# One loop over passes with a late count, x sent straight into the sums, and masks in two transfers: a two-layer relational graph kernel

## What was changed

`acc` no longer begins at zero: SP loads x straight into it ahead of the windows (in a second pass, into a spare place behind it), `add_x` goes, and the DVE waits in each step of layer 0 until x has landed two steps ahead of the window that it adds. All engines enter the loop over passes at once with a count of one, and read the real count at its end; the places and the count are worked out on the DVE in 54 small operations between the first steps of layer 0. Were a window to reach past the x that is loaded, one more pass would be made. The masks of a step come in two transfers of 128 KB; the index loads are issued a step earlier, and the first four steps gather by the index table itself. The DVE's setup is reordered, and the weights of layer 1 (`w1`) are made after the dense stage. Two zero fills of `acc` go. Cut to its core:

```diff
         return (self.turn + self.past * per_pass + (1 - ago)) * each
+
+    def copies(self, each):
+
+        per_pass = (self.total - self.u - 1) // RING
+        return (self.turn + self.past * per_pass) * each
 
...
+
+    DUMP = (NT + WIN - 1) * D
+    ROOM = T * D
...
-        HALF_ACC = NT // 2 * D
+        SETUP_STEPS = 27 + 9 * len(WINDOWS)
+
...
-        def load_passes(eng, kind, layer):
-            count = passes1 if layer else passes
-            return nc.values_load(count[0:1, 0:1], engines=[kind], min_val=1, max_val=-(-NT // WINDOWS[0][1]) + layer,
-                                  skip_runtime_bounds_check_because="a span of node tiles over WIN")
+        MOST_PASSES = -(-NT // WINDOWS[0][1]) + 1
+        def layer_passes(eng, kind, layer, passing):
+
+
+            count = nc.alloc_registers(f"passes{layer}_{eng.engine.value}", engines=[kind])
+            nc.regs_mov(count, 1)
+            with eng.Fori(0, count[kind]) as k:
+                k = k.with_bounds(min_val=0, max_val=MOST_PASSES - 1)
+                eng.wait_ge(layers[layer].start, k + 1)
+                passing(k)
+                eng.wait_ge(ready, 1)
+                eng.reg_load(count[kind], (passes1 if layer else passes0)[0:1, 0:1])
 
...
 
             def x_load(L, s):
+
+                once = s.past < 1
+
+                def to(t):
+                    place = once * ((s.n * T + t) * D) + (1 - once) * (DUMP + s.u * ROOM + t * D)
+                    return place.with_bounds(min_val=0, max_val=DUMP + s.u * ROOM + t * D)
+
+                if s.had(RING):
+                    sp.wait_ge(L.x_in[s.u], s.uses(16, ago=1))
+                    sp.sem_inc(held["sp"], 1)
                 if not s.fixed or s.n < NF // T:
-                    sp.dma_start(x_part[:, s.u],
+                    sp.dma_start(acc[:, bass.ds(to(0), T * D)].rearrange("p (t d) -> p t d", d=D),
                                  x[bass.ds(s.n * (T * P), T * P), :].rearrange("(t p) d -> p t d", p=P)).then_inc(L.x_in[s.u], 16)
                 else:
-                    sp.dma_start(x_part[:, s.u, 0:NF % T],
+                    sp.wait_ge(tail_zero, 1)
+                    sp.dma_start(acc[:, bass.ds(to(0), (NF % T) * D)].rearrange("p (t d) -> p t d", d=D),
                                  x[s.n * T * P:NF * P, :].rearrange("(t p) d -> p t d", p=P)).then_inc(L.x_in[s.u], 16)
-                    sp.dma_start(x_part[0:NR, s.u, NF % T], x[NF * P:N, :]).then_inc(L.x_tail, 16)
+                    sp.dma_start(acc[0:NR, bass.ds(to(NF % T), D)], x[NF * P:N, :]).then_inc(L.x_tail, 16)
...
                 def step(s):
-                    if s.live:
-                        if s.had(RING):
-                            for h in range(2):
-                                sp.wait_ge(L.rows_in[s.u][h], s.uses(8 * T, ago=1))
-                                sp.sem_inc(held["sp"], 1)
-                        sp.dma_start(idx[:, s.u], index[:, bass.ds(s.n * T, T)]).then_inc(L.idx_in[s.u], 16)
+                    i = s.back(-1)
+
+                    if i.live and i.had(RING):
+                        for h in range(2):
+                            sp.wait_ge(L.rows_in[i.u][h], i.uses(8 * T, ago=1))
+                            sp.sem_inc(held["sp"], 1)
+                        sp.dma_start(idx[:, i.u], index[:, bass.ds(i.n * T, T)]).then_inc(L.idx_in[i.u], 16)
                     m = s.back(L.turn_lag)
                     if m.live:
                         if m.had(RING):
                             sp.wait_ge(L.masked_done, m.count(ago=RING))
                             sp.sem_inc(held["sp"], 1)
-                        for p in range(2):
-                            for a2 in range(2):
-                                sp.dma_start(
-                                    mask[a2 * D:a2 * D + D, m.u, p],
-                                    mask_dram[2 * p + a2, bass.ds(m.n * (T * P), T * P)].unsqueeze(0)
-                                    .broadcast_to([D, T * P])).then_inc(L.mask_in[m.u], 16)
+                        by_half = mask_dram.rearrange("(p a) e -> a p e", a=2)
+                        for a2 in range(2):
+                            sp.dma_start(
+                                mask[a2 * D:a2 * D + D, m.u],
+                                by_half[a2, :, bass.ds(m.n * (T * P), T * P)].unsqueeze(0)
...
+            def gathers(L, layer, table, index):
                 def gather(s):
                     if not s.live:
                         return
-                    pool.wait_ge(L.idx_in[s.u], s.uses(16))
+
+                    direct = s.fixed and s.n < RING
+                    if not direct:
+                        pool.wait_ge(L.idx_in[s.u], s.copies(16))
 
                     if s.had(RING):
                         pool.wait_ge(L.twice_done, s.count(ago=RING))
                     pool.sem_inc(held["pool"], 1)
                     for t in range(T):
+                        at = index[:, s.n * T + t:s.n * T + t + 1] if direct else idx[:, s.u, t:t + 1]
                         nc.gpsimd.indirect_dma_start(
                             out=rows[:, s.u, t], out_offset=None, in_=table,
-                            in_offset=bass.IndirectOffsetOnAxis(ap=idx[:, s.u, t:t + 1], axis=0),
+                            in_offset=bass.IndirectOffsetOnAxis(ap=at, axis=0),
                         ).then_inc(L.rows_in[s.u][t // 2], 16)
...
+            dve.wait_ge(layers[0].start, 1)
+
+            dve.wait_ge(src_in, 16)
+            done(dve.tensor_scalar(wide[:], src_i[:], P - 1, None, ALU.bitwise_and))
+            done(dve.tensor_scalar(wide[:], wide[:], NT, None, ALU.mult))
+            done(dve.tensor_scalar(src_h[:], src_i[:], P.bit_length() - 1, None, ALU.arith_shift_right))
+            done(dve.tensor_tensor(src_h[:], src_h[:], wide[:], ALU.add))
...
+            def setup_steps(k):
+
+                had = [0]
+
+                def after(ins):
+                    had[0] += 1
+                    ins.then_inc(c_setup, 1)
+                    dve.wait_ge(c_setup, k * SETUP_STEPS + had[0])
+
+                return after, had
+
+            def make_places(after):
+                dve.wait_ge(span_in, 32)
+                after(dve.tensor_copy(low_f[:], low_i[:]))
+                after(dve.tensor_copy(rel[:], dst_i[:]))
+                after(dve.scalar_tensor_tensor(rel[:], low_f[:], float(-P), rel[:], ALU.mult, ALU.add))
+                after(dve.tensor_scalar(off_f[:], low_f[0:1], float(D), None, ALU.mult))
...
+            def find_early(after):
+
+                after(dve.tensor_scalar(wide[:], iota_i[:, 0:ET], P * WIN - T, None, ALU.bitwise_and))
+                after(dve.tensor_copy(ahead[:], wide[:]))
...
+                after(dve.tensor_tensor(moved_by[:], pass_no[:], early_f[:], ALU.subtract))
+                after(dve.tensor_scalar(at_dump[:], moved_by[:], -0.5, float(DUMP), ALU.is_lt, ALU.mult))
+                after(dve.tensor_scalar(moved_by[:], moved_by[:], 0.0, None, ALU.max))
...
+            def count_passes(after):
+                after(dve.tensor_tensor(wide[0:1], span[0:1, 1], span[0:1, 0], ALU.subtract))
...
+                dve.nop().then_inc(ready, 1)
+
+            between = (make_places, find_early, count_passes)
 
...
+                        dve.wait_ge(L.mask_in[s.u], s.uses(16 * 2))
                         if s.had(2):
...
-                def add_x(s):
-                    dve.wait_ge(L.x_in[s.u], s.uses(16))
-                    if s.fixed and s.n == NF // T:
+                def wait_for_x(s):
+
+                    last = s.fixed and s.n >= LOADED
+                    x_of = Step((QUADS - 1) // RING, (QUADS - 1) % RING, QUADS, s.past) if last else s.back(-X_AHEAD)
+                    dve.wait_ge(L.x_in[x_of.u], x_of.uses(16))
+                    if last:
                         dve.wait_ge(L.x_tail, (s.past + 1) * 16)
-                    before = s.back(X_LAG)
-                    if before.live:
-                        dve.wait_ge(L.added, before.count(each=T))
-                    if s.had(1):
-                        dve.wait_ge(L.x_added, s.count(ago=1))
-                    to = acc[:, bass.ds(s.n * (T * D), T * D)]
-                    dve.scalar_tensor_tensor(to, x_part[:, s.u].rearrange("p t d -> p (t d)"), first_pass[:, 0:1],
-                                             to, ALU.mult, ALU.add).then_inc(L.x_added, 1)
...
                     if lm:
                         split_rest(picked)
                     if lw:
+                        if layer == 0:
+                            wait_for_x(won)
                         add_window(won, 0, at[0])
                     if lm:
                         split_low(picked)
...
+                def passing(k):
+                    if layer == 1:
+                        move(k)
+                    after, had = setup_steps(k)
+                    pipeline(dve, QUADS, L.add_lag, lambda s: step(s, after), k, head=L.head,
```

(137 more changed lines are left out.)

149 lines of the change are left out of this document (66 added, 83 removed).

## The computation

```python
def layer0(feat, weight, src, dst, etypes):      # weight: 16 x 64 x 64
    h_src = feat[src]
    for r in range(16):
        msg = msg + h_src * (etypes == r)[:, None] @ weight[r]
    return segment_sum(msg, dst, 50000)

def layer1(x, src, dst, etypes, weight, w_comp, h_bias, loop_weight):
    W = einsum('rb,bio->rio', w_comp, weight)
    h = segment_sum(einsum('ni,rio->rno', x, W)[etypes, src], dst, n)
    return relu(h + h_bias + x @ loop_weight)

h = maximum(layernorm(x), 0)
x = x + layer0(h, W0, src, dst, edge_type)
h = maximum(layernorm(x), 0)
x = x + layer1(h, src, dst, edge_type, V1, comp1, bias1, loop1)
```

## Baseline

| | before |
|---|---|
| time, median of 3 runs | 1271.17 us (1270.85 to 1272.9) |
| the profiled execution: its time, its span | 1271.76 us, 1270.0 us |
| busy in the span: PE, DVE, ACT, POOL | 87%, 90%, 78%, 67% |
| mean granted clock of TensorE | 0.981 of full speed |
| x loads into `x_part` | 97 of 128.0 KB |
| mask loads | 784 of 64.0 KB, issued on SP |

### Profiler output for the unedited kernel

The page is one execution under the profiler, slowest core; times in us unless marked ns, Lnnn a source line. Parts: engine busy times, 40 slices in busy tenths (PEclk is TensorE's granted clock), DMA queues, the critical chain, the costliest instruction groups (busy, mean ns, idle before and its releaser), DMA issues.

```text
span 1270.0 us, 42881 instructions
## 1 busy us (share of the span) xinstructions
PE 1109.4 (87%) x11073; PEld 958.6 (75%) x11085; DVE 1137.0 (90%) x3196; ACT 989.7 (78%) x3140; POOL 854.7 (67%) x916
## 2 busy tenths in 40 slices
PE   0499999999999999998588689999999999999994
PEld 0387777787878877887477578888888888888884
DVE  6699999999999999999899558888888998889996
ACT  4788888888888888774488557777778888888994
POOL 6777767776766667660577577777777777767750
PEclk9999999999999999999799989999999999999997
DMA  3344444444444444440366533355454555556676
GB/s 91 84 98 102 100 99 96 97 99 95 94 96 92 92 93 93 90 94 14 127 259 250 202 82 78 79 114 126 95 115 114 125 117 121 120 124 139 164 161 148
DMA packets 272231, 145.33 MB, mean 114 GB/s; under 512 B 189361, under 2 KB 240689, under 8 KB 272148
## 3 DMA queue, kind: packets, MB, share of 16 engines
q1 hardware_dynamic: 237172, 116.23, 33.8%
q0 software_dynamic: 25088, 25.74, 12.8%
q10 hardware_dynamic: 9888, 2.41, 0.9%
HBM read 104.55 MB, written 38.89 MB: 113 GB/s over the span
## 4 chain that ended last, share of the span: by engine, by line
DVE 30%; issue 24%; PE 12%; ACT 9%; POOL 9%; DVEq 6%; SPq 5%; DMA 3%; ACTq 0%; POOLq 0%
POOL rows L523 9%; PE ps_y L586 8%; DVE msg L895 6%; DVE acc L944 5%; DVE masked L880 4%; DVE hot L916 3%; ACT twice L715 3%; SPq L435 3%; ACT scratch L697 3%; ACT scratch L682 2%; DVE sums L1079 2%; PE ps_w L602 2%; DVEq L970 2%; DMA rows<-h_dram,idx 1%; PE ps_t L575 1%
## 5 line engine op out<-in xcount | busy, mean ns | idle before, releaser
L586 PE MATMUL ps_y<-w,masked 128*128 128x256 f32 x3136 | 723.6, 384 | 30.8 <-DVE msg L895 28.5
L586 PEld LDWEIGHTS ps_y<-w,masked 128*128 128x128 f32 x3136 | 582.8, 191 | 127.1 <-DVE msg L895 52.1
L523 POOL DMA_INDIRECT rows<-in_x,idx x392 | 383.9, 979 | 170.5 <-issue 126.8
L523 POOL DMA_INDIRECT rows<-h_dram,idx x392 | 379.8, 969 | 133.3 <-issue 126.0
L944 DVE TENSOR_TENSOR acc<-ps_w,acc 128x128 f32 (+2 forms) x784 | 264.3, 337 | 30.3 <-PE ps_w L602 7.8
L880 DVE TENSOR_TENSOR masked<-ps_t,mask 128x512 f32<-128x512 f32 x392 | 267.5, 683 | 21.6 <-PE ps_t L575 19.1
L895 DVE COPY_PREDICATED msg<-sel,ps_y 128x256 f32<-128x256 uint8 x588 | 257.4, 438 | 28.4 <-DVE msg L895 18.8
L602 PE MATMUL ps_w<-msg,hot 128*128 128x64 bf16 x2176 | 214.6, 193 | 8.0 <-DVE acc L944 8.0
L715 ACT ACTIVATE twice<-rows,shift,rstd 128x128 f32<-128x128 f32 x392 | 161.5, 482 | 76.9 <-DVE shift L871 69.8
L602 PE MATMUL ps_w<-low,hot 128*128 128x64 bf16 x2176 | 214.4, 192 | 0.0
L602 PE MATMUL ps_w<-rest,hot 128*128 128x64 bf16 x2176 | 214.3, 193 | 0.0
(11 more groups left out here) (99 smaller groups left out, 1103.8 us busy)
## 6 DMA issues: line engine op xcount, KB each, us to landing
mask<-mask_dram SPq DMA_DIRECT2D x784, 64.0 KB
x_dram<-acc SPq DMA_DIRECT2D x49, 256.0 KB, 2.0
h_dram<-shown SPq DMA_DIRECT2D x49, 256.0 KB, 2.0
x_part<-in_x SPq DMA_DIRECT2D x97, 128.0 KB
dense<-x_dram SPq DMA_DIRECT2D x42, 256.0 KB
out<-dense SPq DMA_DIRECT2D x42, 256.0 KB
rows<-in_x,idx POOLq DMA_INDIRECT x392
rows<-h_dram,idx POOLq DMA_INDIRECT x392
```

Of the source, the lines that this page charges most:

```text
L523: nc.gpsimd.indirect_dma_start(out=rows[:, s.u, t], out_offset=None, in_=table, in_offset=bass.IndirectOffsetOnAxis(ap=idx[:, s.u, t:t + 1 ...
L586: mm = pe.matmul(ps_y[s.u % 2][:, t].rearrange("e b o -> e (b o)"), masked[:, s.u % 2, p, t * P:t * P + P], weights(p), start=(p == 0), st ...
```

## Timing with the edit

Faster: a run takes 3.3% less time than it did.

The kernel after takes 1229.9 us, the median of 4 runs (1227.66 to 1231.09), against 1272.04 us of the kernel before in the same series. The ratio is 0.9665 (95% interval 0.9653 to 0.9677): 42 us, 3.3% less. The profiled execution took 1227.66 us, its span is 1225.9 us.

What follows compares the result with a forecast made beforehand. The prediction took layer 0 as bound by the DVE and the gathers running close together, layer 1 by the gathers, then TensorE. It summed 1271 - 29 - 10 - 3 + 1 = 1230 us, 8 times in 10 between 1212 and 1248.

Steps and rivals of the forecast that it cites:

- layer 0's steps: Layer 0's DVE steps without the addition of x: 8, 15 and 6 us saved, 29 us in all.
- all behind layer 0: After layer 0: 3 us less from earlier indices and fewer mask issues, about 1 us more for reading the count.
- The addition costs the DVE 0.39 us a step.: DVE, layer 0: removing the addition of x takes off 0.39 us a step, from its start to the next instruction's.
- In the first forty steps the gathers become the limit.: Layer 0, first forty steps: gathers at 5.21 us a step become the limit; about 0.2 us a step returns, 8 us.
- the later steps: Layer 0: next forty steps go from 5.64 to 5.25 us, 15 us; last eighteen perhaps 0.35 us each, 6 us.
- Earlier indices and half as many mask issues help layer 1 by 3 us.: Layer 1: earlier indices and half as many mask issues on SP take some waits for `idx`, 3 us.
- Setup: 10 us net.: Start: `w1` moved later, gathers some 6 us sooner, about 17 us of small operations partly hidden; 10 us net gain.
- The 1 us for reading the count at each loop's end: End of each loop over passes: reading the real count costs about 1 us.
- The way to the other side: Gathers hold layer 0's pace, x arrives late, 17 us of small operations stand against 11 saved: about 1277 us; slower, chance 0.04.

## Review

### Why the prediction was right, and where its steps were not

The forecast was 1230 us, and 1229.9 were measured. So close a hit is luck: four terms were off, and their errors cancelled. Between the profiled executions, 44 us apart, layer 0's steps gave 23.6 us where 29 were forecast, the start 13.5 where 10 were, and all behind layer 0 7.1 where 2 were.

**The cause.** Layer 0 was bound by the DVE in all its steps, with the gathers level with it in the first forty, and the queue of SyncE (SP), which issues the loads, ran just behind. The kernel before with x loaded straight into the sums, without the DVE's addition and the two zero fills, gave 22 us (1249.4), about 4 of them by an earlier start. Issuing the masks in two transfers alone gave 8.4 (1263.4). Both gave 36 (1235.9), 5 more than their sum: on top of x the masks took 8.4 us off layer 0's first eighty steps, and alone they took nothing off them. The rest, 6 us, goes with layer 0's earlier start.

**The addition costs the DVE 0.39 us a step.** Mis-sized: 0.26 us came back. The subtraction behind it waits for the result of the choose ahead, so it starts 0.47 us after the choose even with nothing between them; the addition had filled part of that wait (0.73 us apart before). An operation of the same size put back at this place cost 22 us; put where the DVE runs back to back it cost 43. The Trainium skill (VectorE: DVE Perf Modes, The DRAIN you can't avoid) tells of eight copies in a row that took the same time with a semaphore after each as with one after the last, so that the semaphore cost nothing extra there. For this pair the trace does not agree: an instruction that waits for the choose by a semaphore starts 0.47 us after it, one that does not 0.33 us after it. The measurement decides here. The section also calls such a read after write unsafe without a semaphore or an instruction in between; no run here shows that.

**In the first forty steps the gathers become the limit.** Near in size (8 us forecast, 9.3 measured), but the limit did not pass to them. A DVE operation added to the kernel after cost 0.41 us in each of those steps, all the time that it held the engine, so the DVE had no slack behind the gathers. With 0.39 us less its step would have fallen to 5.0 us, below the gathers' 5.2; with what really came back it stopped at 5.18, level with them. The gathers had next to no slack either: with x straight into the sums and two mask transfers in the kernel before, the trace shows no wait of theirs from 100 to 250 us but for their own issues, at 5.16 us a step. So a still shorter DVE step would have gained little there, though no run tried one. For the later steps the forecast was 15 and 6 us, and 11.0 and 3.3 were measured: 23.6 us over layer 0 in place of 29, by the mis-sized 0.39.

**Earlier indices and half as many mask issues help layer 1 by 3 us.** The step that was missed by most. It gave SP no part in layer 0's pace. With four transfers put back the kernel took 1250.3 us, 20 more, where the same sum would have allowed 3: SP's turn, 5.6 us on average, then paces layer 0, whose DVE would step in 5.2 and later 5.5, and 10.6 us go in its first eighty steps; the rest goes in layer 1 and behind it. Before the change this hardly showed, since the DVE's own step took 5.4 and later 5.7; SP's own waits, its slack, were 14.3 us in 400. With x's addition gone from the kernel before and four transfers kept, SP had no such wait left. The four issues also held back layer 1, whose gathers took 7.1 us less with the masks alone. The Trainium skill (Perfetto Trace Analysis, What "DMA-bound" means) names such a case: the issuing engine's track is solid with DMA slices, which are not data movement. The trace agrees in part: with four transfers put back the DMA engines were busy for a share of 0.44 from 100 to 500 us, while SP waited for nobody; but its DMA slices covered only 0.61 of that time, and its own register and semaphore steps between them the rest.

**Setup: 10 us net.** The first window addition came 13.5 us sooner. The forecast had the gathers begin some 6 us sooner than at 26.5 us; they began at 11.0, 15.5 us sooner. The weights of layer 1 moved alone brought the first addition 4.2 us forward and gave 3.5 us, not the 11 that their work held the DVE, since the gathers began no sooner. The zero fills, which the forecast did not price, went with 4.0 us of it: while GpSimd filled `acc`, an instruction of the DVE took 2.8 us in place of 0.17. With the count put ahead of the loop the gathers began at 32.5 us in place of 11.0 and the kernel took 16 us more. So the start was set by when the gathers may begin, more than by the DVE's work ahead of it.

**Small terms.** Earlier indices and gathers straight from the table were worth 4.5 us (1234.4 without them): 5.2 at the start of layer 0 and 3.0 in layer 1, read from one profiled execution each, which are 9.4 us apart where the medians are 4.5, so the two parts are rough. The 1 us for reading the count at each loop's end was not tried by itself. The way to the other side, small operations that stand in full with no gain against them, did not come about.

What stays open: with four transfers put back, 5 of the 22 us between the profiled spans lie between the last gather of layer 1 and the end. SP's queue was without a gap up to the last steps there too, but no run separates this.

### What to carry to other kernels

Price an instruction by the time between its neighbours' starts with it and without it: one that fills a wait for another's result costs less than its own length. Before an engine's step is made shorter, look which other engine has a turn of nearly the same length, and take the queue that only issues transfers as such an engine: its slack is its own waits, not its share of busy time (here SP set the pace with its issues covering 0.61 of the time). Two parts of a change that each relieve one of two close limits are worth more together than apart, and undoing either alone can cost half the gain (of 42 us, 20 with four mask transfers back, and 22 with an operation of the addition's size back).

### What the runs showed of the hardware

In layer 0 an issue of a 64 KB mask transfer holds SP's queue for 0.47 to 0.52 us, and with the steps in between four span 2.5 us; one of 128 KB holds it for 0.65 to 0.68 us, and two span 1.5 us (1.3 in layer 1). So the same bytes cost SP 1.0 to 1.2 us less a step in half as many transfers, which was worth 20 us where SP set the pace and 8 where it mostly did not.

The same DVE operation (256 columns in float32, 0.48 us long) cost 0.23 to 0.25 us a step in the first eighty steps behind an instruction whose result the next one awaits, and 0.41 to 0.44 us between two that are independent.

In each of the three profiled runs in which GpSimd filled 12544 columns of `acc` with zeros until 12.27 us, a DVE instruction of 4 columns that started at 8.8 to 9.5 us took 2.8 to 3.5 us and ended at 12.30; in each of the eight without that fill it took 0.17 us. Why it lasts as long as the fill is not shown.
